# A new order of attention's steps: pairs of slots at the tails, a longer lag in the causal layer, fewer idle matmuls

### What does this kernel compute?

```python
x = x + performer(layernorm(x))       # random-feature attention, 16 heads of 64, then a 128-512-128 FFN
x = x + ffn_block(layernorm(x))       # "layer 0"
x = x + rope_attention(layernorm(x))  # "layer 1": causal
x = x + ffn_block(layernorm(x))       # "layer 2", same weights as layer 0

def ffn_block(x):                     # called with sequences of 512
    h = layernorm(x) * g1 + b1
    q, k, v = h @ Wq, h @ Wk, h @ Wv             # 16 heads of 8
    x = x + softmax(q @ k.T / sqrt(8)) @ v @ Wo
    m = layernorm(x) * g2 + b2
    p = softmax(m @ Wg); w, idx = top_k(p, 2)    # 8 experts, shares w / sum(w)
    ye = gelu(m @ W1[e] + b1[e]) @ W2[e] + b2[e] # every expert, 128-512-128
    return x + sum(w * ye[idx])

def rope_attention(x):                # q and k are turned by rope
    s = q @ k.T / sqrt(8) + causal_mask
    return softmax(s) @ v @ wo + bo
```

### Which lines change?

Near the end of each attention the slots of the second pass stand two to a place (the last six), and both halves of their V follow one place later, where they had two places each. For these six the second pass takes its banks from five (2, 3, 4, 0, 1) instead of three, and what stands between them has two (5, 7). The causal layer's first pass starts one place earlier, its second pass of the later slots where it was. Fewer `awake` steps stand in the lists: 16 to 11 in layers 0 and 2 each, 26 to 13 in layer 1, 10 to 7 ahead of layer 2's second half; ahead of layer 0 there are 19 instead of 16, and there both halves' fz come before the transposes. The first experts' "up" stand earlier among the steps behind attention.

```diff
 def attention_steps(layer, seconds, firsts, between, done=0):
     steps = []
     last_pair = {unit_slots(layer, u)[-1] // 2: u for u in range(len(UNITS))}
-    place_of = {n: at for at, n in enumerate(seconds) if n is not None}
+    place_of = {n: at for at, here in enumerate(seconds) for n in here}
...
     for p in range(len(place_of) // 2):
+        at, together = place_of[2 * p + 1], place_of[2 * p] == place_of[2 * p + 1]
+        latest = [max(a - 1, at + 1) for a, here in enumerate(seconds) if a > at and len(here) == 2]
         for k in range(2):
-            values_at.setdefault(place_of[2 * p + 1] + 2 + k, []).append(("V", layer, p, k))
+            then = at + 1 if together else min([at + 2 + k] + latest)
+            values_at.setdefault(then, []).append(("V", layer, p, k))
         if p in last_pair:
-            turns_at.setdefault(place_of[2 * p + 1] + 5, []).append(("O", layer, last_pair[p]))
+            turns_at.setdefault(at + 2 if together else at + 5, []).append(("O", layer, last_pair[p]))
...
+def alone(slots):
+    return [(n,) for n in slots]
+
+def paired(slots):
+    return [(n, n + 1) for n in slots[::2]]
...
     def attended(layer, last):
-        between = {LEAD + n: s for n, s in {
-            21: [first["pc"]], 22: [first["po"], first["pn"]], 25: [first["pz"], ("fy", layer, 1)], 26: [first["pt"]],
-            27: [first["pl"]], 29: [first["pw"]], 30: [first["pg"]], 31: [first["pb"]],
-            32: [("up", layer, 0, 0)], 34: [("up", layer, 0, 1)]}.items()}
-        between[LEAD + 8] = [("fy", layer, 0)]
+        between = {15: [("fy", layer, 0)], 26: [("fy", layer, 1)], 28: [first["pc"]], 29: [first["po"], first["pn"]],
+                   31: [first["pz"]], 32: [first["pt"]], 33: [first["pl"]], 35: [first["pw"]],
+                   36: [("up", layer, 0, 0), first["pg"]], 37: [("up", layer, 0, 1), first["pb"]]}
...
-        for at in range(1, LEAD + 2):
+        for at in [*range(1, LEAD + 2), 33, 34, 35]:
             between.setdefault(at, []).append(awake(1))
-        for at in range(LEAD + 24, LEAD + 32):
-            between.setdefault(at, []).append(awake(1))
-        steps = attention_steps(layer, [None] * LEAD + list(range(32)), list(range(32)), between)
+        steps = attention_steps(layer, [()] * LEAD + alone(range(26)) + paired(range(26, 32)), list(range(32)), between)
...
-             awake(2), ("rd", 1), ("rf", 0), ("rf", 1), ("rx", 0), a["fs"], ("rx", 1), b["fs"], a["fz"], awake(10),
-             a["ft"], a["fq"], a["fk"], a["fv"], b["fz"], awake(2), b["ft"], b["fk"], b["fq"], b["fv"]]
+             awake(2), ("rd", 1), ("rf", 0), ("rf", 1), ("rx", 0), a["fs"], ("rx", 1), b["fs"], a["fz"], b["fz"],
+             awake(14), a["ft"], awake(1), b["ft"], a["fq"], a["fk"], b["fk"], b["fq"], a["fv"], b["fv"]]
...
-               22: [n["fk"]], 23: [n["fv"]], 25: [n["fy"]]}
-    for at in range(0, 26):
+               22: [n["fk"]], 23: [n["fv"]], 24: [n["fy"]]}
+    for at in range(0, 5):
+        between.setdefault(at, []).append(awake(2))
+    for at in range(24, 27):
         between.setdefault(at, []).append(awake(1))
-    seconds = [0, 1, 2, 3, None, None, 4, 5, 6, 7, None, None] + list(range(8, 24))
-    firsts = [None] * 6 + list(range(8, 24))
+    seconds = [(0, 1), (), (2, 3), (), (), ()] + alone(range(4, 8)) + [(), ()] + alone(range(8, 18)) + paired(range(18, 24))
+    firsts = [None] * 5 + list(range(8, 24))
...
-    steps += [("pc", 1, 1), ("po", 1, 1), awake(10), b["fs"], b["fz"], b["ft"], b["fk"], b["fq"], b["fv"]]
+    steps += [("pc", 1, 1), awake(1), ("po", 1, 1), awake(6), b["fs"], b["fz"], b["ft"], b["fk"], b["fq"], b["fv"]]
...
         elif kind == "S":
+            if step[2] == len(slots[layer]) - 6:
+                ring = (5, 7)
             for n in range(2):
-                banks.place((*step, n), [banks.oldest(scores)])
+                banks.place((*step, n), [banks.oldest((*scores, 0, 1) if ring == (5, 7) else scores)])
```

More of the change, by code:

```diff
@@ L1052, in attention_steps @@
     for at in range(max(len(seconds), len(firsts)) + 6):
-        n = seconds[at] if at < len(seconds) else None
-        f = firsts[at] if at < len(firsts) else None
-        if n is not None:
+        for n in seconds[at] if at < len(seconds) else ():
             steps.append(("S", layer, n))
-        if f is not None:
-            steps.append(("F", layer, f))
+        if at < len(firsts) and firsts[at] is not None:
+            steps.append(("F", layer, firsts[at]))
         steps += max_at.get(at, []) + values_at.get(at, []) + turns_at.get(at, []) + between.get(at, [])
     return steps
+def alone(slots):
+    return [(n,) for n in slots]
+def paired(slots):
+    return [(n, n + 1) for n in slots[::2]]
 def front_steps(layer, half):
@@ L1091, in attended @@
         first = post(layer, 0)
-        between = {LEAD + n: s for n, s in {
-            21: [first["pc"]], 22: [first["po"], first["pn"]], 25: [first["pz"], ("fy", layer, 1)], 26: [first["pt"]],
-            27: [first["pl"]], 29: [first["pw"]], 30: [first["pg"]], 31: [first["pb"]],
-            32: [("up", layer, 0, 0)], 34: [("up", layer, 0, 1)]}.items()}
-        between[LEAD + 8] = [("fy", layer, 0)]
+        between = {15: [("fy", layer, 0)], 26: [("fy", layer, 1)], 28: [first["pc"]], 29: [first["po"], first["pn"]],
+                   31: [first["pz"]], 32: [first["pt"]], 33: [first["pl"]], 35: [first["pw"]],
+                   36: [("up", layer, 0, 0), first["pg"]], 37: [("up", layer, 0, 1), first["pb"]]}
         if layer == 0:
-            between[LEAD + 24] = [("prep",)]
-        for at in range(1, LEAD + 2):
+            between[34] = [("prep",)]
+        for at in [*range(1, LEAD + 2), 33, 34, 35]:
             between.setdefault(at, []).append(awake(1))
-        for at in range(LEAD + 24, LEAD + 32):
-            between.setdefault(at, []).append(awake(1))
-        steps = attention_steps(layer, [None] * LEAD + list(range(32)), list(range(32)), between)
+        steps = attention_steps(layer, [()] * LEAD + alone(range(26)) + paired(range(26, 32)), list(range(32)), between)
         second = post(layer, 1)
```

### What does the profiler show before the change?

How to read it: one execution, slowest core, us unless ns; L and a number is a source line. 1 busy time by engine, 2 the same in 40 slices (tenths; PEclk the granted TensorE clock), 3 DMA queues, 4 the chain that set the end, 5 groups by cost and what they waited for, 6 DMA issues and landing times.

```text
span 552.4 us, 9476 instructions; the slowest of 8 cores (549.7 to 552.4 us)
## 1 busy us (share of the span) xinstructions
PE 512.6 (93%) x3675; PEld 335.0 (61%) x3675; DVE 309.5 (56%) x868; ACT 215.9 (39%) x444; POOL 38.6 (7%) x60
## 2 busy tenths in 40 slices
PE   3799999999879999999989999999899999999996
PEld 3435455557763455558878775455454455579896
DVE  5596778755867677622335645554167777214211
ACT  0233322213311555555434243334314555453542
POOL 2100000300320000000000021021000000000000
PEclk9897999999989999999999999999999999999999
DMA  6768100000000000000000000000000000000000
GB/s 166 185 147 238 31 1 0 1 1 2 2 1 0 1 2 1 1 2 2 0 1 1 2 1 0 2 2 1 1 0 1 1 2 2 0 2 0 11 1 9
DMA packets 14186, 11.42 MB, mean 21 GB/s; under 512 B 3096, under 2 KB 11328, under 8 KB 14144
## 3 DMA queue, kind: packets, MB, share of 16 engines
q1 hardware_dynamic: 14144, 10.83, 7.6%
HBM read 10.57 MB, written 0.26 MB: 20 GB/s over the span
## 4 chain that ended last, share of the span: by engine, by line
PE 80%; DVE 8%; ACT 5%; issue 2%; POOL 1%; DVEq 0%; ACTq 0%
PE ps L1393 13%; PE ps L681 12%; PE ps L1490 10%; PE ps L1480 10%; PE ps L1367 10%; PE ps L1415 7%; PE ps L1498 6%; ACT probs_t L1615 2%; PE ps L1378 1%; PE ps L1424 1%; PE ps L732 1%; PE ps L1339 1%; PE ps L893 1%; DVE q_pos L1926 1%; DVE m_sums_of_squares L510 1%
## 5 line engine op out<-in xcount | busy, mean ns | idle before, releaser
L1615 ACT ACTIVATE probs_t<-ps 128x512 f32<-128x512 f32 (+1 forms) x176 | 92.1, 575 | 108.8 <-PE ps L1393 108.8
L1393 PE MATMUL ps<-queries_and_max,key_variants 32*128 32x256 f32 (+1 forms) x704 | 96.3, 389 | 5.7 <-ACT probs_t L1615 3.8
L1808 DVE TENSOR_REDUCE row_max<-ps 128x1 f32<-128x512 f32 x128 | 81.8, 685 | 28.7 <-PE ps L1367 28.7
L1367 PE MATMUL ps<-key_variants,query_groups 32*128 32x512 f32 (+3 forms) x384 | 92.8, 573 | 0.0
L1393 PEld LDWEIGHTS ps<-queries_and_max,key_variants 32*128 32x128 f32 x704 | 62.4, 184 | 38.0 <-issue 34.4
L1654 ACT ACTIVATE moe_hidden<-ps,ffn_b 128x256 f32<-128x256 f32 x128 | 52.3, 471 | 48.8 <-PE ps L1480 48.8
L1490 PEld LDWEIGHTS ps<-ffn_w,moe_hidden 128*128 128x128 f32 x512 | 61.5, 192 | 1.6 <-ACT moe_hidden L1654 0.3
L1490 PE MATMUL ps<-ffn_w,moe_hidden 128*128 128x128 f32 x512 | 62.3, 275 | 0.0
L1480 PE MATMUL ps<-moe_xt,ffn_w 128*128 128x256 f32 x256 | 61.5, 383 | 0.0
L1415 PE MATMUL ps<-probs_t,v_stack 128*32 128x256 f32 (+1 forms) x704 | 53.7, 381 | 1.1 <-ACT out_t L1625 0.8
L681 PE MATMUL ps<-a_wkp,m_yt 128*128 128x512 f32 x112 | 53.8, 613 | 0.6 <-DVE m_tile_max L519 0.6
(11 more groups left out here) (246 smaller groups left out, 511.6 us busy)
## 6 DMA issues: line engine op xcount, KB each, us to landing
x_every<-in_L_attn_a_x SPq DMA_DIRECT2D x8, 256.0 KB, 7.4
ffn_w<-in_L_ffn_W SPq DMA_DIRECT2D x1, 2048.0 KB
a_wk<-in_L_attn_a_Wk SPq DMA_DIRECT2D x1, 512.0 KB, 3.6
a_wq<-in_L_attn_a_Wq SPq DMA_DIRECT2D x1, 512.0 KB, 6.8
a_wv<-in_L_attn_a_Wv SPq DMA_DIRECT2D x1, 512.0 KB, 7.0
a_wo<-in_L_attn_a_Wo SPq DMA_DIRECT2D x1, 512.0 KB, 8.4
a_w<-in_L_attn_a_W SPq DMA_DIRECT2D x2, 256.0 KB, 3.3
rope_cos<-in_rope_cos SPq DMA_DIRECT2D x1, 256.0 KB, 4.3
```

The lines of the kernel that those rows point to most:

```text
L1367: last = t.matmul(o[:, at_col:at_col + keys(layer, i)], qg[rows, g, i * P:(i + 1) * P], kv[rows, layer % 2, variant(g), 0:keys(layer, i)], ...
L1393: last = t.matmul(banks.whole((*step, k))[:, at_col:at_col + many], kv[rows, layer % 2, variant(g), kt * P:(kt + 1) * P], qm[rows, unit % ...
L1615: banks.take((*step, k), s.activation(pt[:, n % 6, k, 0:wide], banks.whole((*step, k))[:, 0:wide], ACT.Exp, scale=scale))
L1808: made = v.reduce_max(dst, src, AX.X)
```

### What were the times without the change?

| what | value |
|---|---|
| time, median of 2 runs | 555.74 us (555.21 to 556.26) |
| profiled execution | 554.38 us, span of its slowest core 552.4 us |
| TensorE (PE) matmuls | 512.6 us busy, 93% |
| VectorE (DVE) | 309.5 us, 56% |
| ScalarE (ACT) | 215.9 us, 39% |
| matmuls of `stay_awake` (L1498) | 168 records, 50.5 us |
| chain that ended last | PE 80%, DVE 8%, ACT 5% |
| mean granted clock of TensorE | 0.987 on the slowest core |

### What was predicted before the run?

TensorE, 93% busy with 80% of the chain, was taken to bound the kernel; savings of 6.4, 5, 2 and 1 us sum to 14.4 (541.3 us), and about 2 us of returning waits make 543 us, range 536 to 551.

### Did it help?

Change in run time: -5.4%.

The changed kernel takes 526.01 us (median), the kernel before 556.73 us beside it: a ratio of 0.9464, with a 95% interval of 0.9444 to 0.9485. It is 5.4% faster. The forecast was 543 us, with a range of 536 to 551; the change did 2.4 times what was forecast (30.7 us against 12.7), in the right direction. The profiled execution took 525.62 us, with spans of 521.4 to 523.7 us.

A forecast was written before the change was run, and what follows sets the result against it.

The forecast's parts named there:

- fewer idle matmuls: Whole kernel: fillers of `stay_awake` cut from 84 to 61; where the chain runs through them, a filler is time, not cover.
- the first front: Ahead of layer 0: both z ready together save one round trip, four more fillers cover 1.83 us of idleness; about 2 us.
- little new waiting: Paired tails: pairs need four of five banks, ScalarE at about 1.1 us a slot follows TensorE's 1.6 us.
- a loss of 2.5 us at its start: Causal layer's start: it has waits already, and the first pass begins one place earlier, nearer the rope; 2.5 us given back.
- 3.2 us in each tail: Tails of layers 0 and 2: eight fillers become three, each holding the chain 0.63 us; 6.4 us in all.
- 7.5 in the causal layer: Causal layer: 26 fillers become 13, each about 0.6 us of TensorE's time; about 7.5 us, net 5 us.
- 1 ahead of layer 2's second half: Before layer 2's second half: ten fillers become seven; 1 us if the norm's own chain is shorter than the old run.
- a fixed time (1.06 us for a slot): Tails of layers 0 and 2: score matmuls taken at 1.06 us, with fillers of 0.63 us between them.
- The waits that were to come back: Whole kernel: waits that the removed fillers had hidden return, about 2 us, moving 541.3 us to 543.
- The way that was named for a slower kernel: Causal slots and paired tails wait, clock halves in some 20 us; 558 us, chance 0.03 for slower by over 2%.

### Why the forecast had the direction and missed the size

The change made the kernel 5.4% faster, 30.7 us (556.73 to 526.01), where 12.7 were forecast (555.74 to 543). The main cause is one that the forecast did not count: small matmuls of the two score passes that ran one behind the other now run at the same time on different rows of TensorE. By the stages that is 15.8 us of the gain (6.1 in the causal layer by different row groups, 5.2 and 4.5 by the pairs at the tails, with what came with them). The cause that it did count, fewer idle matmuls, gave 11.7 us, and the first front 2.4; the causal layer's new start took 2.1 back. The sum is 27.8, where the stages measured 27.5 from core to core. What else is in the 30.7 us of the medians is open, but for 1.05 us of half clock in the first front of three of the eight cores before. The forecast's sum failed in two terms: the pairs at the tails were priced at nothing but "little new waiting", where they brought 9.7 us, and the longer lag of the causal layer only as a loss of 2.5 us at its start, where the row groups that it changed brought 6.1.

**The cause that was counted.** Fewer idle matmuls stood on TensorE's critical path. With their number cut and nothing else, the kernel before came to a ratio of 0.9759 (0.9692 to 0.9825), 11.7 us by the stages that it touched. The forecast's terms for the same fillers (3.2 us in each tail, 7.5 in the causal layer, 1 ahead of layer 2's second half) made 14.9. All were somewhat high: 2.6 and 2.2 came in the tails of layers 0 and 2, 6.9 in layer 1 with layer 2's front. Ahead of that front ten fillers became seven, but now 1.24 us of waiting for `front_z` follow them: from the output projection to the first scores are 7.44 us before and 7.14 after. Those fillers had covered a wait, and removing them gave 0.3 us.

**The cause that was missed, the main cause of the error.** The forecast priced score matmuls at a fixed time (1.06 us for a slot) and treated pairs and lag only as a question of new waits. In fact score matmuls of 32 rows that stand next to each other on different row groups run at the same time. In the causal layer the lag of six put slots of equal parity together, on the same rows; a lag of seven puts heads 0 and 1 beside heads 2 and 3. A place with both passes fell from 1.92 to 1.08 us. With only the row groups exchanged in the kernel before (lag six, all fillers), layer 1 went from 82.40 to 74.49 us, ratio 0.9886 (0.9854 to 0.9918); exchanged back in the changed kernel, layer 1 rose from 67.01 to 71.43 with lag and fillers untouched. So it is the parity that pays; what the slack of the longer lag is worth beside it, no run showed alone. At the tails two slots of a pair fill all four groups, 1.09 us for sixteen records where one slot's eight took 1.06. With the slots of layers 0 and 2 put back to one a place these took 2.6 us more each, and with those of layer 1 put back it took 4.5 us more. Both runs also put back the three banks and moved steps or fillers. So this part of the 15.8 us is shown for the pairs with what belongs to them, and the overlap's own share is read from rows: in layer 1 three pairs take 3.4 us, six slots alone 5.9.

**Layer 1 as a sum.** 82.4 us before; 6.9 less by fewer fillers (75.5); 6.1 less by different row groups (69.4, measured with both edits in one kernel at a lag of six); 4.5 less by the paired tail. That gives 64.9, and the changed kernel took 67.0. The missing 2.1 us fit the new arrangement of the layer's start, where slots stand in pairs with their values one place later. From the layer's first matmul of the second pass to the fifth slot's are 16.7 us in the changed kernel (316.00 to 332.71), and 12.6 with the old start, fewer fillers and the groups exchanged (318.62 to 331.18); 0.9 of the 4.1 us are a first pass that now stands ahead. TensorE waited there twice 0.67 us for ScalarE and 0.88 and 0.49 us for GpSimd's masked probabilities, 2.7 us together, and not at all in that other kernel. The forecast had given back 2.5 us there, about the right price. No run put the start back alone, so the 2.1 stays a remainder.

**The first front.** The forecast gave 2 us to having both halves' z (the scaled, normalized tokens) ahead of their transposes and to the longer run of fillers. From the first transpose to the first scores, cores at full clock went from 6.5 to 4.1 us: the 2.4 us are those of the order, with waits of 0.71, 0.29 and 0.66 us between projections and transposes gone but for 0.17, and one filler less between. The longer run only filled the 1.83 us ahead of the transpose, which came no earlier. On three of the eight cores before, the slowest among them, the projections behind that gap ran at half clock (granted 0.55, 1.06 us a pair of records where the others took 0.59), and the span was 7.5 us; the changed kernel has that on none of its eight. Whether it is the filled gap that keeps the clock up was not tried alone.

**The waits that were to come back.** 2 us were given to them. About that came by the fillers alone: with only their number cut, TensorE waited about 0.4 us more in each of layers 0 and 2 and 0.9 more in layer 1 (5.2 after 4.3). The overlap brought more, as its places became shorter than ScalarE's work: in layer 1 the second pass waited 0.9 us for ScalarE with the fewer fillers, 2.7 with the groups exchanged as well, and 3.8 in the changed kernel, 2.5 of them at fast places that have no such wait when its groups are exchanged back. Beside this the exchange of groups was worth 7.9 us with all fillers in place, 6.1 with the fewer, and 4.4 in the full change. The way that was named for a slower kernel, a clock at half speed in those gaps, did not occur: the granted clock was 1.00 in the attention stages of both kernels.

**What could have been read beforehand.** Layers 0 and 2 of the kernel before already had an odd lag (seven), and its timeline of TensorE in layer 2 shows it:

```profile
462.86 0.48 PE L1393 MATMUL ps<-queries_and_max,key_variants 32*128 32x256 f32 x2
462.88 0.70 PE L1367 MATMUL ps<-key_variants,query_groups 32*128 32x512 f32 x2
463.18 0.60 PE L1393 MATMUL ps<-queries_and_max,key_variants 32*128 32x256 f32 x4
463.42 0.59 PE L1367 MATMUL ps<-key_variants,query_groups 32*128 32x512 f32 x2
463.61 0.38 PE L1393 MATMUL ps<-queries_and_max,key_variants 32*128 32x256 f32 x2
463.94 0.64 PE L1415 MATMUL ps<-probs_t,v_stack 128*32 128x256 f32 x8
```

Both passes take 1.08 us there (462.86 to 463.94). In layer 1 of the same kernel, with the same widths, they come one behind the other, in 1.92 us (366.14 to 368.06):

```profile
366.14 1.13 PE L1393 MATMUL ps<-queries_and_max,key_variants 32*128 32x256 f32 x8
367.11 1.02 PE L1367 MATMUL ps<-key_variants,query_groups 32*128 32x512 f32 x4
368.06 0.64 PE L1415 MATMUL ps<-probs_t,v_stack 128*32 128x256 f32 x8
```

That contrast, with the parity in the slots' heads, was the missing term. The Trainium skill, page "TensorE: Matmul & The Clock Gate", section "Part 3: Packing small matmuls — row/col tiling", says that matmuls of few rows placed on different 32-row tiles of the array run concurrently. By that rule pairing and an odd lag are gains in themselves, and the trace agrees: 1.09 us for two slots, 1.06 for one.

### What carries over to other kernels?

Where matmuls use only a part of TensorE's rows, cost a schedule by the row groups of neighbours and not by the sum of their durations; look in the timeline whether the rows of two groups interleave or follow each other, and let the parity of a lag be chosen for it. A filler on the critical chain is worth its time only where no later wait takes it back: take out fillers and look what the engine waits for next, as the 1.24 us for `front_z` here. Once matmuls run together, the engine behind them can become the limit, and part of the gain stays there, as the waits for ScalarE here (0.9 us to 2.7).

### What did the hardware show that was not expected?

- In both kernels the steps stand in the list with the whole second pass of a place (8 records) ahead of its first pass (4). Yet by the recorded starts the first pass's first record begins 0.02 us after the second pass's first (350.65 and 350.63), ahead of six records of the second pass. On the same row groups (the changed kernel with the groups exchanged back) the first pass begins only 0.96 us later (346.94, 347.90). So by these records matmuls on free row groups start ahead of earlier ones on a busy group.
- A group's own figures can hide the overlap. With only the row groups exchanged in the kernel before, the second pass stays at 96.3 us busy and 389 ns a record, and the first pass even rises (92.8 to 95.9 us, 573 to 581 ns), though layer 1 became 7.9 us shorter. TensorE's busy time in layer 1 (78.25 to 70.15 us) and the timeline show it. Only where two slots of one pass overlap, at the tails, does the pass's busy time fall (96.3 to 89.4 us), and the mean of a record stays 389 ns there too.
